# One transfer per row of x in place of two, with runs of 4 KB in place of 2 KB

**Profile.** How to read it: one execution, slowest core, us unless ns; L and a number is a source line. 1 busy time by engine, 2 the same in 40 slices (tenths; PEclk the granted TensorE clock), 3 DMA queues, 4 the chain that set the end, 5 groups by cost and what they waited for, 6 DMA issues and landing times.

```text
span 151.3 us, 2561 instructions; the slowest of 8 cores (150.4 to 151.3 us)
## 1 busy us (share of the span) xinstructions
PE 143.7 (95%) x670; PEld 117.9 (78%) x670; DVE 108.4 (72%) x225; ACT 76.0 (50%) x138; POOL 30.1 (20%) x48
## 2 busy tenths in 40 slices
PE   4979999999999999999999999999999999999980
PEld 5866989888887888788888888887888878888980
DVE  0798989889498995968669768189491694464883
ACT  3283336665599532954248543467344483133640
POOL 1129959439000050000500005000032000000000
PEclk9999999999999999999999999999999999999999
DMA  4999201800300012110221101211003110030003
GB/s 120 217 261 325 87 4 10 119 12 2 69 6 0 0 39 71 47 46 9 57 60 47 45 5 35 65 51 52 10 16 80 48 49 20 0 139 6 0 0 139
DMA packets 8990, 8.96 MB, mean 59 GB/s; under 512 B 2064, under 2 KB 6288, under 8 KB 8976
## 3 DMA queue, kind: packets, MB, share of 16 engines
q1 hardware_dynamic: 8032, 7.48, 17.4%
q0 software_dynamic: 944, 1.31, 5.1%
HBM read 4.59 MB, written 1.05 MB: 37 GB/s over the span
## 4 chain that ended last, share of the span: by engine, by line
PE 90%; DMA 4%; issue 1%; ACT 1%; DVE 1%; SPq 1%; DVEq 0%; ACTq 0%
PE ps_a L337 26%; PE ps_z L347 8%; PE ps_z L346 8%; PE ps_z L348 8%; PE ps_v L347 7%; PE ps_v L346 7%; PE ps_v L348 7%; DMA staging<-adj_t 4%; PE ps_r L347 4%; PE ps_r L337 4%; PE ps_r L346 4%; PE ps_r L348 4%; PE ps_z L361 2%; PE ps_v L361 2%; PE ps_z L376 1%
## 5 line engine op out<-in xcount | busy, mean ns | idle before, releaser
L317 POOL DMA_DIRECT2D staging<-staging x16 | 8.0, 507 | 68.6 <-DVE staging L772 68.6
L570 ACT ACTIVATE a_hi<-ps_a 128x512 fp32r<-128x512 f32 x14 | 8.3, 597 | 18.5 <-PE ps_a L337 18.5
L735 DVE TENSOR_TENSOR a_lo<-ps_a,a_hi 128x512 fp32r<-128x512 f32 x14 | 9.4, 687 | 9.3 <-ACT a_hi L570 9.3
L337 PE MATMUL ps_a<-adj_hi,nat_hi 128*128 128x512 f32 x56 | 16.0, 399 | 0.0
L337 PE MATMUL ps_a<-adj_lo,nat_hi 128*128 128x512 f32 x56 | 15.6, 397 | 0.0
L337 PE MATMUL ps_a<-adj_hi,nat_lo 128*128 128x512 f32 x56 | 15.5, 396 | 0.0
L798 DVE TENSOR_TENSOR r<-ps_r,hu 128x512 f32<-128x512 f32 x12 | 8.3, 692 | 9.8 <-PE ps_r L348 9.7
L604 ACT ACTIVATE r<-r,gate_bias 128x512 f32<-128x512 f32 x12 | 8.4, 722 | 11.5 <-DVE r L798 11.5
L822 DVE TENSOR_TENSOR v<-v,z 128x512 f32<-128x512 f32 x10 | 6.9, 692 | 9.3 <-ACT v L632 9.3
L337 PEld LDWEIGHTS ps_a<-adj_hi,nat_hi 128*128 128x128 f32 x56 | 10.4, 188 | 2.8 <-issue 0.5
L337 PEld LDWEIGHTS ps_a<-adj_hi,nat_lo 128*128 128x128 f32 x56 | 10.5, 188 | 2.5
(11 more groups left out here) (109 smaller groups left out, 341.6 us busy)
## 6 DMA issues: line engine op xcount, KB each, us to landing
staging<-staging SPq DMA_DIRECT2D x48, 32.0 KB, 1.9
xs<-x SPq DMA_DIRECT2D x4, 256.0 KB, 5.1
staging<-adj_t SPq DMA_DIRECT2D x4, 256.0 KB, 6.8
outs<-xs SPq DMA_DIRECT2D x32, 32.0 KB, 1.9
w_sum<-gate_weights SPq DMA_DIRECT2D x3, 256.0 KB, 7.9
w_sum<-gate_weights POOLq DMA_DIRECT2D x3, 256.0 KB, 4.5
w_sum<-u_weights SPq DMA_DIRECT2D x2, 256.0 KB, 8.1
staging<-staging POOLq DMA_DIRECT2D x16, 32.0 KB, 1.8
```

Of the source, the lines that this page charges most:

```text
L317: pool.dma_start(landed_square(e, (e + 2) % G), state_square(e, (e + 2) % G)).then_inc(opposite_moved[c], 16)
L337: return pe.matmul(mix_bank[q][j][:], rows[s][:, k, tile(j)], columns[:, k, :], start=start, stop=stop, skip_group_check=True)
L570: act.activation(to, sums, ACT.Copy).then_inc(a_hi_ready, 1)
L735: dve.tensor_tensor(to, sums, high.bitcast(F32), ALU.subtract).then_inc(a_lo_ready, 1)
```

**Old kernel.**

- time, median of 3 runs: 152.68 us (152.66 to 152.77)
- the profiled execution: its time: 152.87 us
- the profiled execution: its span: 151.3 us (cores 150.4 to 151.3)
- TensorE matmul busy: 143.7 us, 95%
- TensorE weight load busy: 117.9 us, 78%
- VectorE busy: 108.4 us, 72%
- ScalarE busy: 76.0 us, 50%
- GpSimd busy: 30.1 us, 20%
- granted TensorE clock, mean of each core: 0.995 to 1.000

**Reference program.**

```python
h = relu(layernorm(x))                      # x: (16, 512, 256), f32
x = x + (adj @ h) @ weight + bias           # adj: (512, 512)
h = relu(layernorm(x))
for _ in range(3):
    a = adj @ h
    av = concat([a, a])
    z = sigmoid(av @ w3.T + b3 + h @ u3.T + bu3)
    r = sigmoid(av @ w4.T + b4 + h @ u3.T + bu3)
    v = tanh(av @ w5.T + b5 + (r * h) @ u5.T + bu5)
    h = (1 - z) * h + z * v
out = x + h
```

**Change tried.** Each row of x is laid out in memory as (128, 4, 256), and loaded in one transfer of 512 KB, where it was two transfers of 256 KB with (128, 2, 256) each. There is one semaphore for a row, and the statistics of both halves wait for it. The transfers of row 1, which stood before and behind the first weight, become one ahead of it. The split of the work by halves on the engines stays.

```diff
-        x_loaded = [[sem(f"x_loaded{s}_{b}") for b in range(J)] for s in range(ROWS)]
+        x_loaded = [sem(f"x_loaded{s}") for s in range(ROWS)]
...
-            def load_x(s, b):
-                sp.dma_start(xs[s][:, half(b), :], x[s, b]).then_inc(x_loaded[s][b], 16)
+            def load_x(s):
+                sp.dma_start(xs[s][:], x[s]).then_inc(x_loaded[s], 16)
...
-            load_x(0, 0)
-            load_x(0, 1)
+            load_x(0)
             for k in range(T):
                 load_adj(k)
             sp.dma_start(bias_row[:], l0_bias.partition_broadcast(P)).then_inc(bias_row_loaded, 16)
-            load_x(1, 0)
+            load_x(1)
             sp.dma_start(w_sum[:, W0], l0_weight).then_inc(w_loaded[W0], 16)
-            load_x(1, 1)
...
             def norm_stats(k, b):
                 if k < 2:
-                    dve.wait_ge(x_loaded[k][b], 16)
+                    dve.wait_ge(x_loaded[k], 16)
```

More of the change, by code:

```diff
@@ L21, in adjacency_blocks_kernel @@
 def adjacency_blocks_kernel(nc, x, adj_t, l0_weight, l0_bias, gate_weights, u_weights, gate_biases, out):
-    ROWS, J, _, HALF, D = x.shape
-    T = J * HALF
+    ROWS, _, T, D = x.shape
     N = T * P
+    J = D // P
+    HALF = T // J
     STEPS = 3
@@ L949 @@
     shared = {name: np.ascontiguousarray(a) for name, a in shared.items()}
-    halves = x.reshape(B, P, J, T // J, D).transpose(0, 2, 1, 3, 4)
-    in_maps = [{"x": np.ascontiguousarray(halves[c * rows:(c + 1) * rows]), **shared} for c in range(CORES)]
+    in_maps = [{"x": np.ascontiguousarray(x[c * rows:(c + 1) * rows].reshape(rows, P, T, D)), **shared}
+               for c in range(CORES)]
     nc = build_program({name: a.shape for name, a in in_maps[0].items()}, (rows, J, P, N))
```

**Effect.** The kernel now needs 1.6% more time.

| | before | after |
|---|---|---|
| time, median of 6 runs each | 152.72 us (152.64 to 152.86) | 156.22 us (153.87 to 156.62) |
| ratio after / before | | 1.0159, 95% interval 1.0091 to 1.0228 |
| the profiled execution: its time | 152.87 us | 155.48 us |
| its span, slowest core | 151.3 us | 153.9 us |
| its spans, fastest to slowest core | 150.4 to 151.3 us | 150.8 to 153.9 us |

The kernel became slower by 3.5 us in the median. (The ratio leaves out the three slowest runs of the kernel after, which lie more than 1.5% above its fastest; by the runs that it keeps the loss is about 2.4 us.) A second set of runs gave 155.88 us against 152.56 us. The kernel before is not quite free of late cores either: of its 19 runs in that second set, four took 153.75 to 155.60 us, each with one to three cores longer than the rest.

A forecast was written before the change was run, and what follows sets the result against it. TensorE, busy 95% of the span, was taken to carry the opening's delay to the end: VectorE 0.6 us later, less its 0.36 us slack, TensorE waiting about 0.25 us, about +0.3 us in sum; 152.95 us, range 152.40 to 153.50 us.

The forecast's parts named there:

- The opening goes to the end almost whole: TensorE, busy 95% of the span from the first real matmul at 9.1 us, passes an opening delay or gain on.
- The whole row is usable at about 5.0 us, 0.6 us later than half of it: VectorE's start on row 0: 4.40 us on half a row, about 5.0 us on the whole 512 KB, 0.6 us later.
- Taking one issue off brings the adjacency sooner by 0.2 to 0.5 us, and that is at worst not used: Opening loads: one issue less, about 0.4 us, lands adjacency block 0 0.2 to 0.5 us sooner, unused behind ScalarE's delay.
- Waiting for the whole row costs about 0.3 us: VectorE finishes block 0's low part at 10.34 us; TensorE waits about 0.25 us; the sum is about +0.3 us.
- ScalarE's idle time of 0.60 us takes the delay: ScalarE's idle between first normalised tiles (7.71 us) and adjacency block 0 (8.31 us) absorbs the delay; first matmul keeps its place.
- The longer runs save some overhead: Row loads: less short-run overhead ahead of the adjacency; in the faster case, 4 KB runs land the row by about 4.7 us.
- The rest of the kernel does not change: After the opening, TensorE runs nearly without a gap, so the rest should not change.

**Why the prediction was wrong.**

The prediction was 152.95 us (152.40 to 153.50), and the kernel took 156.22 us. The direction was right and the size was not. The main cause of the outcome is that the single transfer of row 0 lets the adjacency blocks go out 0.46 us sooner (at 1.51 us in place of 1.97 us), right behind a row of which VectorE now needs every byte. The row's last bytes then land late on one core of each pair of neighbours. With the blocks alone held back to 1.92 us, the kernel took 153.83 us against 155.88 us on the same chip. The rest, 1.3 us, is of the size of what the wait for a whole row costs by itself: the kernel before with that wait alone took 1.5 us more.

- *The opening goes to the end almost whole.* Right in kind, but the loss grew on the way. The slowest core's first real matmul moved by 1.9 us, from 9.09 to 10.98 us, and its span by 2.6 us, from 151.3 to 153.9 us, since TensorE then ran at half its clock for a while.
- *The whole row is usable at about 5.0 us, 0.6 us later than half of it.* This is the step that failed. It took the moment at which one core had moved as many bytes as the row has, and added the 1.15 us that the first half had needed from there to its use (which gives 5.1 us for the row's 524 KB, not 5.0 us; the slip is small). Four cores even bettered it, at 4.42 to 4.80 us. The other four started at 5.58, 5.71, 6.43 and 7.01 us, and the time is that of the slowest: the term of 0.6 us was up to 2.6 us. Bytes moved do not say whose bytes they are: the late core had moved 741 KB by 5 us, more than its 524 KB row, and the row landed at 6.91 us.
- *Taking one issue off brings the adjacency sooner by 0.2 to 0.5 us, and that is at worst not used.* Wrong, and it is the larger half of the miss. The blocks do go out sooner; they were taken as a gain or nothing, and they cost 2.05 us. In the slowest core block 0 was there 0.6 us sooner (7.73 us against 8.36 us, when the transposes behind it start), and ScalarE took it up only at 10.22 us.
- *Waiting for the whole row costs about 0.3 us.* The kernel before, with a wait for both halves alone, took 154.15 us against 152.65 us: 1.5 us. The mechanism was right and the term five times too small.
- *ScalarE's idle time of 0.60 us takes the delay.* It could take 0.6 us, not 2.6 us; behind that the first matmul moved with the row.
- *The clock was not in the sum.* In the slowest core TensorE idled from 8.58 to 10.98 us, and the granted clock was 0.50 from 11 to 14 us; the first 22 matmuls took 6.89 us, not 5.28 us. With 9 transposes put into that gap the clock stayed at 1.00 on all cores, the latest core took 5.8 us from its first real matmul to the end of that group, and the time was 154.92 us against 155.88 us.
- *The longer runs save some overhead.* No gain and no loss can be seen: the kernel after with runs of 2 KB in its single transfer took 156.22 us as well.
- *The rest of the kernel does not change.* Nearly. One transfer for row 1 ahead of the first weight, alone, took 154.18 us (ratio 1.0014 to 1.0125), and row 1's statistics then wait on some cores, though the slowest core of its profile was late by row 0. With the blocks held back, the slowest core of one profile had row 0 at 5.33 us and lost its time to row 1 and the first weight, whose high part had to wait for its transfer until 15.69 us (12.7 to 13.3 us in the kernel before). How much of this is in the measured loss is open.

Why the lead does such harm is argued, not shown. In the kernel after, from 5 to 6 us, the cores of the profile moved 41 to 205 GB/s, against 320 to 369 GB/s from 3 to 4 us, so a share of the row that is not through by 5 us lands beyond that stretch. The requests of the adjacency right behind the row can push such a share there. What makes that stretch, which the kernel before has as well (29 to 164 GB/s), was not tried. In all 28 pairs of the seven profiles with a single transfer the core that ended up late had moved less than its neighbour from 2 to 3 us already (in the kernel after 70 against 217 KB, 119 against 225, 139 against 221, 98 against 246), so it starts behind; why it does is open. The lead is also not the whole story of a late row: with row 0 in two transfers of 64 partitions each and the blocks at 2.33 us, all eight cores started at 5.72 to 6.30 us. By the Trainium skill, HBM Reference, section Specifications (TRN2), the two cores of a pair share the bandwidth of their memory. That fits the pairs, in which one core was always the later one, but no run here tried a core with its neighbour idle. By the Trainium skill, DMA: Bandwidth & Descriptors, section Why a DMA increments its semaphore by 16 and not by 1, the engines of one transfer finish independently and the full count comes with the last. That fits a row that is late while more bytes than its own have moved.

**What to carry to other kernels.**

A first transfer that gates everything should be small, and what is issued right behind it is a rival of its last bytes: taking an issue away in front of bulk loads can make the critical one land later. Here 0.41 us of lead made the latest landing 6.61 us in place of 5.79 us and cost 2.05 us in the median time. Look at the landing on all cores, not on the one whose page is shown, since the slowest of eight sets the time, and one core of each pair may be late while its neighbour is early. When the opening slips, look at the granted clock of the first real matmuls: idle time ahead of them can be paid a second time, about 1 us here on the late cores.

**What the runs showed of the hardware.**

- In every profile with a single transfer for row 0 (seven of them, with four pairs each) exactly one of the neighbours 0/1, 2/3, 4/5 and 6/7 started its statistics at 5.06 us or later, and the other at 4.84 us or sooner, and the later one had moved fewer bytes from 2 to 3 us: in the kernel after 6.43, 5.71, 7.01 and 5.58 us against 4.58, 4.80, 4.42 and 4.57 us, with the blocks held back to 2.75 us 5.26, 5.21, 5.22 and 5.06 us against 4.35, 4.43, 4.50 and 4.36 us. Which of the two is late changes from run to run.
- With 0.41 us more between two issues of one queue, the row's and the first adjacency block's, the time was 2.05 us shorter.
- The cores have a stretch near 5 to 6 us in which the DMA engines are busy and move little: 41 GB/s at a busy share of 0.61 on core 5 of the kernel after, 59 GB/s at 1.06 on core 4. The kernel before has it too, with 29 to 164 GB/s; with the blocks held back to 2.75 us it is 100 to 252 GB/s.
- TensorE's granted clock fell to 0.50 as core 5 of the kernel after took up real work behind 2.4 us of idle time, although transposes had run until 8.58 us. Idle times of that kind went both ways: it fell behind 1.49 us (core 6 of the kernel after) and stayed at 1.00 behind 2.52 us (core 1 with row 0 in two transfers of 64 partitions).
